# A four-layer graph network on one core: weights loaded a stage ahead, sources' places compared by ScalarE, and a last pass that norms and stores its own blocks

## The diff under test

- **Places by ACT.** The 52 comparisons leave DVE. In their stead ACT runs, behind each of its notes from the fifth (n = 4) to note 55, `find_spots`: eight activations |place − i| of 128x128 and one max(0, 1 − that) of 128x1024, in bfloat16. It waits for PE two comparisons back, as DVE did.
- **Weights a stage ahead.** `linear` takes weights that are already held (`held`, `held_hidden`) and a list `ahead` of loads for later stages, which SP issues behind its own. Wo2's and the three of key, value and query are loaded in the Wo1 stage; Wp in the value pass, behind load VR of its ring; W1, b1 and W2 in the Wp stage; W_in in the feed-forward stage. The rows of gain and shift get a semaphore of their own, for which POOL alone waits.
- **Heads.** `divide_heads` is gone. In the Wp stage (`heads=True`) DVE takes maximum and reciprocal of the sums once, and divides each block (`divide`, three turns ahead) straight into the staging buffer; ACT's `put` is left out there.
- **Last pass.** `aggregate_pass` and `norm_and_store` become `last_pass`: the loop over groups is unrolled, one-hots are made two groups ahead, and at the places of `Posts` DVE finishes a block: it adds, measures, takes the inverse root itself, centres, and copies the result to `g.x` as well. ACT drains into `acc`, by rank. SP stores each block in two parts: its first 53 rows, and its other 75; those of the last block, which don't exist, go to rows 53 to 127 of the output, and those are written once more, from `g.x`, when all has been stored.
- A scratch buffer of the score pass (`far`) moves into `acc`.

```diff
+                def find_spots(c):
+                    if c:
+                        act.wait_ge(spotted, c)
+                    for j in range(EIGHT):
+                        at = c * EIGHT + j
+                        step = act.activation(far[:, j, :], g.iota_t[:, 0:P], ACT.Abs, scale=-1.0, bias=place_s[:, at:at + 1])
+                    step.then_inc(measured, 1)
+                    act.wait_ge(measured, c + 1)
+                    if c >= 2:
+                        act.wait_ge(located, c - 1)
+                    act.activation(spot[c % 2], far, ACT.Relu, scale=-1.0, bias=1.0).then_inc(spotted, 1)
...
-                pipelined(act, sends, few, [(0, note)])
+                for n in range(sends):
+                    note(Turn(n // few, n % few, few))
+                    if few <= n < few + EC // EIGHT:
+                        find_spots(n - few)
...
-                for c in range(EC // EIGHT):
-                    if c >= 2:
-                        dve.wait_ge(located, c - 1)
-                    dve.tensor_tensor(spot[c % 2], bc(g.iota_t[:, 0:P], 1, EIGHT), bc(place_s[:, c * EIGHT:(c + 1) * EIGHT], 2, P),
-                                      ALU.is_equal).then_inc(spotted, 1)
...
+                for to, ap in ahead:
+                    sp.dma_start(to, ap, allow_slow_non_contiguous=len(to.shape) == 2).then_inc(ahead_in, 16)
...
-                stages = [(3, put)]
+                stages = [(3, put)] * (not heads)
...
-                    pool.wait_ge(w_in, 16 * n_loads)
+                    pool.wait_ge(rows_in, 16 * len(rows))
...
+                def divide(t):
+                    wait(dve, turned, t.n - (ring - 1))
+                    a, d = (ins[0][:, bass.ds(t.n, 1), c0:c1].rearrange("p o n -> p (o n)") for c0, c1 in ((0, D), (D, D + H)))
+                    dve.tensor_tensor(stage[t.q][:, :].rearrange("p (h d) -> p h d", h=H), a.rearrange("p (h d) -> p h d", h=H),
+                                      bc(d, 2, HD), ALU.mult).then_inc(staged, 1)
+                if heads:
+                    sums = ins[0][:, :, D:D + H]
+                    dve.tensor_scalar(sums, sums, 1e-30, None, ALU.max).then_inc(summed, 1)
+                    dve.wait_ge(summed, 1)
+                    dve.reciprocal(sums, sums).then_inc(ready, 1)
+                    dve.wait_ge(ready, 1)
+                steps = [(3, divide)] * heads + [(1 + early, keep)] + [(-1, soft_sum)] * (func == "ssp") + [(-1, part)] * in_parts
...
+def last_pass(core, g, acc, table, idx, loc, plan, weight, plus, to):
+    NT, NB, groups, ring = g.NT, g.NB, g.NT // U, g.RING
+    AHEAD, few = 2, g.N - (g.NB - 1) * P
+    posts = Posts(g, (Posts.TURN,), 0)
...
+                sp.wait_ge(placed, 1)
+                for k in range(NB):
+                    q = k % 2
+                    b = block_of_rank(core.nc, g, plan, SPE, k)
+                    other = load_one(core.nc, SPE, place, k, 0, NB - 2)
+                    sp.wait_ge(centred, k + 1)
+                    sp.dma_start(g.out[bass.ds(b * P, few), :], normed[q][0:few, :]).then_inc(stored[q], 16)
+                    sp.dma_start(g.out[bass.ds(other * P + few, P - few), :], normed[q][few:P, :]).then_inc(stored[q], 16)
+                for q in range(2):
+                    sp.wait_ge(stored[q], 32 * len(range(q, NB, 2)))
+                sp.wait_ge(kept, NB)
+                sp.dma_start(g.out[few:P, :], to[few:P, 0, :]).then_inc(again, 16)
+                sp.wait_ge(again, 16)
...
+                def finish(k):
+                    q, b = k % 2, block_of_rank(core.nc, g, plan, DVE, k)
+                    dve.wait_ge(drained, k + 1)
+                    if k:
+                        dve.wait_ge(centred, k)
+                    dve.tensor_tensor(value[:, :], acc[:, k, 0:D], flat(plus)[:, bass.ds(b * D, D)], ALU.add).then_inc(added, 1)
+                    dve.wait_ge(added, k + 1)
+                    dve.bn_stats(stats[:, :], value[:, :]).then_inc(measured, 1)
+                    dve.wait_ge(measured, k + 1)
+                    dve.sem_inc(go, 1)
+                    dve.bn_aggr(moments[:, :], stats[:, :]).then_inc(joined, 1)
+                    dve.wait_ge(joined, k + 1)
+                    invert_root(dve, link, moments[:, 1:2], rstd[:, :], bits, part_f)
+                    if k >= 2:
+                        dve.wait_ge(stored[q], 32 * (k // 2))
+                        dve.wait_ge(kept, k - 1)
+                    dve.tensor_scalar(normed[q][:, :], value[:, :], moments[:, 0:1], rstd[:, 0:1], ALU.subtract, ALU.mult)\
+                        .then_inc(centred, 1)
+                    dve.wait_ge(centred, k + 1)
+                    dve.tensor_copy(flat(to)[:, bass.ds(b * D, D)], normed[q][:, :]).then_inc(kept, 1)
...
+                for n in range(AHEAD):
+                    make_hot(n)
...
+                for n in range(posts.places):
+                    if n + AHEAD < groups:
+                        make_hot(n + AHEAD)
+                    for _, k in posts.after(n):
+                        finish(k)
...
+        w_p = sb("w_p", [P, KT, D])
...
+                    with nc.sbuf_tensor("m", [P, g.NB, D], F32) as m, nc.sbuf_tensor("w_o2", [P, KT, D], F32) as w_o2:
+                        linear(core, g, [sums[:, :, 0:D]], [[w["L0_gnn_Wo1"]]], bias_at["bo1"], "ssp", dst=m,
+                               side=Targets(g, sent, half), ahead=[
+                                   *pieces(w_o2, w["L0_gnn_Wo2"]),
+                                   *pieces(w_kvq, w["L1_gnn_Wk"], w["L1_gnn_Wv"], w["L1_gnn_Wq"])])
...
+        last_pass(core, g, sums, by_relation(1), by_target, loc_d, g.by_dst, g.norm, x3, g.x)
```

More of the change, by code:

```diff
@@ L834, in linear @@
            norm=None, hidden=None, again=None,
-           before=ACT.Copy, side=None, cut_into=None):
+           before=ACT.Copy, side=None, cut_into=None, held_hidden=None, ahead=(), heads=False):
     NB, ring = g.NB, g.LRING
-    ins_kts = [a.shape[2] // P for a in ins]
+    ins_kts = [D // P if heads else a.shape[2] // P for a in ins]
     ins_kt = sum(ins_kts)
@@ L872, in linear @@
         if hidden is not None:
-            hw, hb = s.sb("hw", [P, ins_kt, kt * P]), s.sb("hb", [P, kt])
+            hw, hb = held_hidden if held_hidden is not None else (s.sb("hw", [P, ins_kt, kt * P]), s.sb("hb", [P, kt]))
             operand = [s.sb(f"hT{q}", [P, kt, P]) for q in range(ring)]
@@ L903, in linear @@
             s.sem(n) for n in ("shown", "gelued", "absed", "exped", "lned", "half_set"))
-        side_in, mixed = s.sem("side_in"), s.sem("mixed")
+        side_in, mixed, rows_in, ahead_in, summed, ready = (
+            s.sem(n) for n in ("side_in", "mixed", "rows_in", "ahead_in", "summed", "ready"))
         added = [taken[0]] + [s.sem(f"added{k}") for k in range(1, len(plus))]
         n_loads = sum(len(p) for p in weights) if held is None else 0
-        n_loads += 2 * early + len(rows)
+        n_loads += 2 * (hidden is not None and held_hidden is None)
         def target(t, c0, c1):
@@ L927, in _ @@
                 for row, ap in zip(rows, norm or ()):
-                    sp.dma_start(row[:, :], ap.partition_broadcast(P)).then_inc(w_in, 16)
-                if hidden is not None:
+                    sp.dma_start(row[:, :], ap.partition_broadcast(P)).then_inc(rows_in, 16)
+                if hidden is not None and held_hidden is None:
                     sp.dma_start(hw[:, :, :], hidden[0].rearrange("(k p) n -> p k n", p=P)).then_inc(w_in, 16)
@@ L953, in _ @@
                     sp.wait_ge(taken[-1], NB)
+                if rows:
+                    sp.wait_ge(rows_in, 16 * len(rows))
+                if ahead:
+                    sp.wait_ge(ahead_in, 16 * len(ahead))
                 if side is not None:
@@ L1935, in _ @@
                     sp.dma_start(val[q][:, :, 0:D], g.v_sorted[:, n * U:(n + 1) * U, :]).then_inc(loaded[q], 16)
+                    if n == VR:
+                        for to, ap in ahead:
+                            sp.dma_start(to, ap).then_inc(ahead_in, 16)
+                sp.wait_ge(ahead_in, 16 * len(ahead))
             @block.scalar
@@ L2057, in _ @@
                 unrolled(groups, [(2, join), (2, lower), (0, add(0)), (2, choose_norm), (0, add(1)), (0, add(2)), (0, add(3))])
-def divide_heads(core, g, acc):
-    with core.phase() as s:
-        step = s.sem("step")
-        with core.nc.Block() as block:
-            @block.vector
-            def _(dve):
-                link = chain(dve, step)
-                den, num = acc[:, :, D:D + H], acc[:, :, 0:D].rearrange("p b (h d) -> p b h d", h=H)
-                link(dve.tensor_scalar(den, den, 1e-30, None, ALU.max))
-                link(dve.reciprocal(den, den))
-                link(dve.tensor_tensor(num, num, bc(den, 3, HD), ALU.mult))
 class Relations:
@@ L2249, in graph_layers, with pieces @@
         half = (sent + last) // 2
-        with nc.sbuf_tensor("m", [P, g.NB, D], F32) as m:
```

(8 more changed lines are left out.)

235 lines of the change are left out of this document (102 added, 133 removed).

## What the kernel has to compute

```
x = layernorm(x + L0(x))   # messages: h[src] * filter(edge_attr) * weight, summed by dst,
                           # then ssp(m @ Wo1 + bo1) @ Wo2 + bo2, plus x
x = layernorm(x + L1(x))   # attention over edges (8 heads): softmax by dst, heads divided by their sums,
                           # @ Wp + bp, norm with gain and shift; feed-forward W1, gelu, W2, norm again
x = layernorm(x + L2(x))   # h = x @ W_in + b_in; three times
                           # h = relu(mean(h[src]) @ W_agg + h @ W_self + b); @ W_out
x = layernorm(x + L3(x))   # two relation convolutions (8 relations from 4 bases):
                           # sum over edges of (x @ W[type])[src] / count, + x @ root + bias
return x
```

## Baseline

| what | value |
|---|---|
| median of three runs | 6600.42 us (6594.85, 6600.42, 6607.00) |
| profiled execution | 6596.57 us, its span 6594.8 us |
| busy, PE / DVE / ACT / POOL | 64% / 47% / 28% / 68% of the span |
| granted TensorE clock, mean | 0.817 |
| sends of the source records, L570 | 455.7 us busy, 416 of them |
| gathers of the last aggregation, L1275 | 437.0 us busy, 440 of them |

### Profiler output for the unedited kernel

How to read it: one execution, slowest core, us unless ns; L and a number is a source line. 1 busy time by engine, 2 the same in 40 slices (tenths; PEclk the granted TensorE clock), 3 DMA queues, 4 the chain that set the end, 5 groups by cost and what they waited for, 6 DMA issues and landing times. The chain is left out here.

```text
span 6594.8 us, 75926 instructions
## 1 busy us (share of the span) xinstructions
PE 4219.8 (64%) x20428; PEld 2957.2 (45%) x20491; DVE 3130.8 (47%) x6389; ACT 1818.7 (28%) x4089; POOL 4481.3 (68%) x4303
## 2 busy tenths in 40 slices
PE   3000788888876666577697555455578867886554
PEld 2000566666544544366595333333344445554333
DVE  9500455555458888866645322232234444442223
ACT  1000566666435555366373000000000000000000
POOL 3777777777668888455421777677677757776775
PEclk6555899999889899799898677766778889987786
DMA  3111222222146666455201555555566644444333
GB/s 86 45 53 53 70 74 75 75 75 74 23 149 211 211 212 213 131 144 148 63 1 64 162 161 163 152 161 163 145 187 199 206 134 148 147 149 103 102 99 94
DMA packets 450732, 812.01 MB, mean 123 GB/s; under 512 B 144428, under 2 KB 300041, under 8 KB 443916
## 3 DMA queue, kind: packets, MB, share of 16 engines
q0 software_dynamic: 209808, 566.12, 30.4%
q1 hardware_dynamic: 240636, 242.29, 11.6%
HBM read 650.48 MB, written 157.63 MB: 123 GB/s over the span
## 5 line engine op out<-in xcount | busy, mean ns | idle before, releaser
L1455 POOL DMA_INDIRECT p_rows<-table,idx_s x1320 | 1285.4, 974 | 574.3 <-issue 377.0
L1500 PE MATMUL p_psA<-p_rows,p_hot 128*128 128x256 bf16 (+1 forms) x4840 | 928.5, 358 | 722.6 <-DMA p_rows<-table,idx_s 534.3
L1500 PEld LDWEIGHTS p_psA<-p_rows,p_hot 128*128 128x128 bf16 (+1 forms) x4840 | 636.1, 137 | 987.9 <-issue 840.2
L570 POOL DMA_INDIRECT rec_s<-p_rec_out,p_row_s x416 | 455.7, 1095 | 223.1 <-issue 126.2
L584 POOL DMA_INDIRECT p_space<-h_table,p_space x440 | 474.2, 1078 | 134.1 <-issue 134.1
L1455 POOL DMA_INDIRECT p_rows<-rel_table,edge_d x440 | 430.7, 979 | 178.9 <-issue 130.1
L1275 POOL DMA_INDIRECT p_rows<-rel_table,edge_d x440 | 437.0, 993 | 161.4 <-issue 133.2
L654 PE MATMUL p_psW<-p_wf,p_upto 128*128 128x256 f32 x1760 | 461.7, 421 | 118.2 <-DVE p_upto L803 117.4
L1739 POOL DMA_INDIRECT p_kg<-kv_table,edge_d x440 | 424.5, 965 | 146.4 <-issue 111.0
L376 POOL DMA_INDIRECT rec_d<-edge_d,norm x416 | 410.9, 988 | 158.3 <-issue 125.9
L1876 DVE TENSOR_REDUCE sums<-p_psM 128x8 f32<-128x1024 f32 x440 | 516.9, 1215 | 2.1 <-PE p_psM L1802 1.8
(11 more groups left out here) (342 smaller groups left out, 8803.2 us busy)
## 6 DMA issues: line engine op xcount, KB each, us to landing
v_sorted<-p_kg SPq DMA_DIRECT2D x110, 512.0 KB, 4.2
p_val<-v_sorted SPq DMA_DIRECT2D x110, 512.0 KB, 3.7
rel_table<-p_o SPq DMA_DIRECT2D x50, 1024.0 KB
p_rows<-table,idx_s POOLq DMA_INDIRECT x1320, 3.1
p_space<-rec_s SPq DMA_DIRECT2D x110, 136.0 KB, 2.1
p_rows<-rel_table,edge_d POOLq DMA_INDIRECT x880, 2.8
p_rec_out<-edge_attr SPq DMA_DIRECT2D x103, 128.0 KB, 2.3
table<-p_o SPq DMA_DIRECT2D x50, 192.0 KB
```

Of the source, the lines that this page charges most:

```text
L570: pool.indirect_dma_start(g.rec_s_rows, bass.IndirectOffsetOnAxis(ap=row_s[:, n * U + u:n * U + u + 1], axis=0), rec_out[q][:, u, :], None ...
L1455: pool.indirect_dma_start(rows[q][:, u, :], None, table, bass.IndirectOffsetOnAxis(ap=idx(n * U + u), axis=0))\
L1500: step = pe.matmul(psA[:, bass.ds(at[u], D)], hot[q][:, u, :], rows[q][:, u, c * D:(c + 1) * D], start=False, stop=(c == terms - 1), skip_ ...
```

## Expected

No engine bounds the whole (POOL, the longest, is 68% busy); each stage has its own limit. −16.9 −5.0 −9.9 −2.4 +0 −22.4 −2.0 = −58.6 from 6596.57 gives 6538.0, on the median 6541.8 us; range 6527 to 6556.

## Timing with the edit

New time over old: 0.9922, so faster.

The changed kernel took 6547.66 us (median of four runs, 6543.14 to 6550.65) where the kernel before took 6599.93: a ratio of 0.9922, 95% interval 0.9909 to 0.9934, 52 us less. Forecast were 6541.8 and 58.6 less. The profiled executions differ by 48.0 us of span (6594.8 and 6546.8).

What follows compares the result with a forecast made beforehand.

Steps and rivals of the forecast that it cites:

- Sends: Send stage: comparisons on ScalarE speed 26 sends, then POOL waits 8.9 us for the late fifth load; net −16.9 us.
- the 25.8: Send stage: us saved by 26 sends at a pitch of 1.275 instead of 2.27, if the load is no hindrance.
- a: Send stage gains nothing: sends stay at 1.97 or lose the gain to load waits; 6558.7 us, chance 0.10.
- b: Send stage: the fifth load comes as early as the sends need it; −8.9, 6532.9 us, chance 0.10.
- Weights ahead: Dense stages: TensorE starts without waiting for weights; key/value/query −5.0, feed-forward −9.9, W_in −2.4 us; up to half could be lost.
- Heads: Wp stage: earlier TensorE start, −12.0 us, against one more DVE operation a block, +12.0; sum 0 (−1.9 to +8.8).
- +12.0, 0.48 a block: Wp stage, where DVE is the limit: the division adds 0.48 us to each of 25 blocks, near the free value.
- Rival c: Wp stage is slowed: the division costs the upper 0.83 us a block; +8.8, 6550.6 us, chance 0.08.
- The drain: End of the run: last block's chain, its 53-row store and the rewrite end at 6572.4 instead of 6594.8; −22.4 us.
- The pass: Last pass's gathers: nothing reaches POOL except hots that come earlier or later; −2 us (−10.5 to +4).
- lower bound: Last pass: −10.5 us, from the project pass's gathers, 560.3 us with the same chain on DVE, against 570.8.
- Rival d: Last pass: each block's slow 53-row store holds the gathers, and POOL, 4.06 us; +101.5, 6643.3 us, chance 0.03.

Runs made afterwards that it cites:

- e8: Changed kernel with SP's 40 fills of the target records issued one behind each load of attributes from the fifth on: ratio 0.989, send stage 1672.9 us.
- e2: Changed kernel again, with no edit but masks on counts loaded from memory: 6536.6 us, ratio 0.9912 to the kernel before.
- e6: Changed kernel with heads divided in a stage of their own again, Wp's weights still loaded early: ratio 0.991; the two stages take 64.7 us.
- e9: Changed kernel with later fills, heads divided in their own stage, and the 53 rows stored as 48 and 5: 6522.33 us, ratio 0.989.
- e12: Changed kernel once more, with the masks only, beside the others on the same chip: 6534.58 us, ratio 0.9906.
- e10: Kernel before with DVE still comparing places, each two-input comparison replaced by eight 128x128 tensor-with-scalar ones: ratio 0.9982, send stage 1688.8 us.

## Looking back

### Why the prediction was right

The time lay in the range, and the first table shows which steps made it.

- **Sends** (−16.9; −16.7, and −16.6 to −19.1 with that part alone): both halves right, the pitch of 0.97 and the load that comes late; with the load early, e8 has the rest of the 25.8. Rivals a and b are out. The Trainium skill, "SBUF — State Buffer", section "SBUF: two separate sides", has the rule that a VectorE operation with two SBUF inputs takes the port pair from a GpSimd operation that reads SBUF: 1.97 with two inputs, 1.09 with one, agree, and so do the sends beside the sort and the gather beside the one-input reduction. Its box, which names only the fast modes for DMAs issued by GpSimd, was rightly not followed.
- **Weights ahead** (−17.3; −18.3): right at each start. That the start moves the end held for key, value and query and for feed-forward: over all profiles 85.1 to 87.3 us without the change and 79.8 to 80.4 with it, 219.7 to 220.5 and 208.8 to 210.2. It did not always hold for W_in: 46.1 to 47.2 without the change and 42.8 to 46.3 with it. In four of these eight profiles it takes 46.2 or 46.3, and in them the granted clock stays at 0.50 for the first 10 us, as shown for e2; there the start's 2.4 us bring at most 1. The clock is what the prediction left out; that the 1.5 us more of feed-forward are the clock too is argued from its first 20 us only.
- **Heads** (0; −4.2): the step "+12.0, 0.48 a block" failed in size. It took the division as nearly free and left the centring as long as it was; measured is the reverse, a division of 0.827 and a centring of 0.402, and the stage 8.3 longer. (The two lines' own times grew by 11 us in sum and DVE's busy time by 8.8, since the records of neighbouring operations overlap.) Rival c is out: its price for the division is right, but the centring gave back half of it. e6 shows that the fold itself earns nothing.
- **The drain** (−22.4; −22.6): right, with its 53-row store; in all profiles the end takes 34.2 to 34.5 us from the last drain before, and 11.9 after (10.4 in e9, which confirms where those 4 us come from).
- **The pass** (−2.0; +3.8 with the opening and the last landing): wrong in sign. "Nothing that the change does there reaches POOL", save hots that come earlier or later, was the step that failed: the hots reach POOL directly and not by PE's waits, since a gather that starts while one is made lasts until 0.82 us behind that operation, and so does the new copy. The gathers' stretch is 574.2 to 578.9 us in the six profiles of this last pass and 564.1 to 574.3 in the seven of the old one, 6 us more on average. The project pass was no fair lower bound, since it makes a one-hot with one operation and not two. Rival d did not come: what lies between the gathers is 133.8 us in both traces.
- **What no step had:** the score pass (+7.9) and the table passes (+2.9 in all) differ from one execution to the next. In e12, with a score pass of 880.9 in its profile, the gain is 59.5 us between medians, next to the 58.6 of the sum; in e2 it was 58 and in the first series 52.3. The forecast's error of 6 us is of the size of this spread, and no more can be read from it. That the sum came so near is in part luck: the heads gave 4.2 us more than forecast and the pass 5.8 less.

### What to carry to other kernels

A DMA that GpSimd issues can be held by a DVE operation that reads two tensors from SBUF, until that ends: look at what DVE reads beside it, and move such work to ScalarE or cut it into short operations. A wait that you take away uncovers the next: look in the queue of whoever feeds the faster engine, and count its transfers; the same reordering was worth 10 us behind the faster sends and nothing before them. An operation moved into a stage costs what it adds to the engine that is the limit there, and a whole stage of 9.6 us can cost as little standing alone as folded in. Before a difference of some us in an untouched stage is explained, take a second profile of the same kernel, and put the granted clock beside the length.

### What the runs showed of the hardware

- A DMA that GpSimd issues, 0.97 us alone, took 1.97 beside DVE comparisons of 1.215 us with two tensor inputs, up to 4.16 beside a scan of 4.49 us with two, 1.09 beside comparisons of some 0.3 us with one (e10), and 0.99 instead of 0.95 beside a reduction of 1.22 us with one; beside ScalarE's comparisons it took 0.97. The held ones ended 0.77 to 0.85 us behind the operation. Two inputs are not the only case: beside the copy at the end of a block in the last pass (L1627, one input, 0.29 us) eleven gathers took 1.04 to 1.06.
- In Wp a centring step or a division of 0.40 us on DVE took up to 0.85 and 0.90 when one of POOL's element-wise instructions (0.73) ran at its start, and ended 0.15 or 0.28 us behind it; DVE's copies from PSUM beside the same work took 0.40 to 0.43.
- The score pass, the same work each time, took 879.7 to 887.7 us in fourteen profiles, with a granted clock of 0.91 to 0.89.
- A store of 53 rows needed about 4.1 us from its issue (worked out from what SP waited for: 4.06 before, 4.2 until the rewrite after); stores of 75 and 128 rows landed after 1.6 to 1.8, and one of 48 and one of 5 were both done within 2.6 (e9).
